# Graph and expert layers on one core: the products of the sort's second order move from GpSimd to ScalarE

**Profiler page.** One profiled execution on the slowest core, in us unless ns is written; L12 is line 12 of the kernel. 1 busy time (PEld: TensorE's weight loads), 2 busy tenths in 40 slices (PEclk: granted clock), 3 DMA queues, 4 the chain that ended last, 5 costly groups with the idle time before them and its releaser, 6 DMA issues. The chain is left out here.

```text
span 5975.0 us, 72487 instructions
## 1 busy us (share of the span) xinstructions
PE 4121.4 (69%) x17820; PEld 3225.2 (54%) x17821; DVE 3711.5 (62%) x7395; ACT 866.9 (15%) x2417; POOL 3062.1 (51%) x2845
## 2 busy tenths in 40 slices
PE   6577777666666666666673399999257776666549
PEld 3377674544444544444453288888145555444437
DVE  8999996666666666666675011111467777777741
ACT  0233331000000400000033022222110000000602
POOL 0266665777776277777732400000557777776111
PEclk8899998898998898998997699999679999898869
DMA  4200002333333233333321222211423333332330
GB/s 158 62 1 0 0 0 79 104 103 104 103 103 93 72 102 104 103 103 103 103 68 49 99 84 70 91 66 60 147 87 93 91 91 94 92 94 78 116 120 19
DMA packets 251961, 494.35 MB, mean 83 GB/s; under 512 B 61557, under 2 KB 145184, under 8 KB 251840
## 3 DMA queue, kind: packets, MB, share of 16 engines
q0 software_dynamic: 125632, 344.11, 19.3%
q1 hardware_dynamic: 125120, 147.87, 7.4%
q10 hardware_dynamic: 1088, 1.05, 0.1%
HBM read 486.30 MB, written 90.68 MB: 97 GB/s over the span
## 5 line engine op out<-in xcount | busy, mean ns | idle before, releaser
L978 PE MATMUL sum_sums<-sum_got,sum_onehot 128*128 x7104 | 1981.3, 432 | 1072.3 <-DVE acc L1179 646.2
L978 PEld LDWEIGHTS sum_sums<-sum_got,sum_onehot 128*128 128x128 f32 x7104 | 1452.6, 214 | 1582.5 <-issue 1366.0
L1179 DVE TENSOR_TENSOR acc<-acc,sum_sums 128x257 f32 (+1 forms) x3552 | 1497.3, 422 | 888.4 <-PE sum_sums L978 407.6
L913 POOL DMA_INDIRECT sum_got<-xn,edge_row x1568 | 1574.3, 1004 | 616.8 <-issue 460.6
L913 POOL DMA_INDIRECT sum_got<-h,edge_row x784 | 759.7, 969 | 361.3 <-issue 238.5
L1136 DVE TENSOR_TENSOR sum_onehot<-iota,edge_local 128x512 f32<-128x512 f32 x900 | 616.2, 685 | 6.9 <-PEq L2350 6.8
L1706 POOL DMA_INDIRECT moe_out_c_got<-moe_out,place_i x98 | 96.4, 984 | 880.6 <-PEq L1664 851.0
L1937 DVE TENSOR_TENSOR moe_f_y<-moe_f_ps_y,moe_b 128x256 f32<-128x256 f32 x112 | 42.4, 420 | 704.9 <-PE moe_f_ps_y L1872 704.9
L1872 PE MATMUL moe_f_ps_y<-xb,moe_f_hT 128*128 128x256 f32 x1792 | 428.7, 382 | 0.0
L1856 PE MATMUL moe_f_ps_h<-moe_f_xT,xb 128*128 128x256 f32 x1792 | 424.9, 380 | 0.0
L250 POOL TENSOR_TENSOR acc<-acc,edge_row 128x686 f32<-128x686 f32 x112 | 230.5, 2058 | 334.5 <-DVE acc L494 334.5
(11 more groups left out here) (489 smaller groups left out, 4246.0 us busy)
## 6 DMA issues: line engine op xcount, KB each, us to landing
xb<-in_L_ffn_W SPq DMA_DIRECT2D x112, 1024.0 KB
sum_got<-xn,edge_row POOLq DMA_INDIRECT x1568
moe_in<-acc SPq DMA_DIRECT2D x28, 512.0 KB, 7.4
moe_f_xin<-moe_in SPq DMA_DIRECT2D x56, 256.0 KB
moe_out<-moe_f_y SPq DMA_DIRECT2D x56, 256.0 KB
xn<-xb SPq DMA_DIRECT2D x14, 896.0 KB, 6.7
sum_got<-h,edge_row POOLq DMA_INDIRECT x784
h<-xb SPq DMA_DIRECT2D x7, 896.0 KB, 4.0
```

The costliest lines, as they stand in the source:

```text
L913: pool.indirect_dma_start(got[:, c % SU, 0:D], None, source, bass.IndirectOffsetOnAxis(ap=p.edge_row[:, c:c + 1], axis=0)).then_inc(s_got[ ...
L978: mm = nc.tensor.matmul(sums[k % 2][j], onehot[:, (k % QUARTERS) * HALF + j, :], flat(got[:, bass.ds(where[n % PLAN], 1), :]), start=True, ...
L1179: v.tensor_tensor(a, a, sums[k % 2][j], ALU.add).then_inc(s_added[j], 1)
```

**Old kernel.**

| What | Time |
|---|---|
| median of 3 runs | 5978.69 us (5974.65 to 5981.84) |
| the profiled execution's own time | 5976.92 us |
| its span in the profile | 5975.0 us |
| placing loop in the trace (first one-hot to last copy) | 237.55 to about 898.3 us |

**Computes.**

```python
# x (6250, 256), src and dst (100000,) int, edge_weight (100000,)
neigh = x[col];  agg = segment_sum(neigh, row, num_segments=n)          # first graph layer, row = src, col = dst
...
gathered = edge_weight[:, None] * node_states[edge_src]                 # second graph layer
aggregate = segment_sum(gathered, edge_dst, num_segments=n)
```

**Modification.** GpSimd makes only the product of order 0. ScalarE makes both products of order 1, column by column: for each of a batch's seven columns one activation scaled by the record and one scaled by the weight. TensorE waits for GpSimd's semaphore in order 0 and for ScalarE's in order 1.

```diff
@@ gpsimd
-                        for k in range(2):
-                            pool.wait_ge(s_col[k], n + 1)
-                            nc.gpsimd.tensor_tensor(scaled(k, slot, 0), col_hot[k][slot], wide(edge_rec[k][:, at], GC),
-                                                    ALU.mult).then_inc(s_value[k], 1)
+                        pool.wait_ge(s_col[0], n + 1)
+                        nc.gpsimd.tensor_tensor(scaled(0, slot, 0), col_hot[0][slot], wide(edge_rec[0][:, at], GC),
+                                                ALU.mult).then_inc(s_value, 1)
@@ scalar, weigh(i, h, b)
                 for j in range(BATCH):
                     at = bass.ds(2 * GC * i + GC * h + BATCH * b + j, 1)
-                    last = nc.scalar.activation(scaled(1, slot, 1)[:, j, :], col_hot[1][slot][:, j, :], ACT.Copy,
-                                                scale=weight[:, at])
+                    for f, value in enumerate((edge_rec[1], weight)):
+                        last = nc.scalar.activation(scaled(1, slot, f)[:, j, :], col_hot[1][slot][:, j, :], ACT.Copy,
+                                                    scale=value[:, at])
                 last.then_inc(s_scaled, 1)
@@ tensor, place()
                                 pe.wait_ge(s_lane[k], n + 1)
-                                pe.wait_ge(s_value[k], n + 1)
-                                if k:
-                                    pe.wait_ge(s_scaled, n + 1)
+                                pe.wait_ge(s_scaled if k else s_value, n + 1)
```

More of the change, by code:

```diff
@@ L195, in sort_edges_and_normalize @@
         s_pool, s_small = s("s_pool"), s("s_small")
-        s_lane, s_col, s_value, s_placed, s_whole = (
-            [s(f"{name}{k}") for k in range(2)] for name in ("s_lane", "s_col", "s_value", "s_placed", "s_whole"))
-        s_scaled = s("s_scaled")
+        s_lane, s_col, s_placed, s_whole = (
+            [s(f"{name}{k}") for k in range(2)] for name in ("s_lane", "s_col", "s_placed", "s_whole"))
+        s_value, s_scaled = s("s_value"), s("s_scaled")
         s_seen, s_tools, s_mask, s_counted, s_full, s_excl, s_base, s_again, s_rank, s_pos = (
```

**Outcome.** Run time went down by 1.6%.

The changed kernel takes 5878.06 us (median of 8 runs, 5871.11 to 5881.25) where the kernel before takes 5976.29 us (median of 8 runs, 5970.84 to 5981.84). The ratio is 0.9835, with a 95% interval of 0.9824 to 0.9845: 98 us less, between 93 and 105.

A forecast was written before the change was run, and what follows sets the result against it. The prediction took VectorE to bound the placing loop before and after the change. 112 x 1.14 = 128 us saved, less about 15 us given back, left about 113 us gained: 5866 us, range 5846 to 5910.

The forecast's parts named there:

- VectorE and GpSimd take turns: In the sort's placing loop, each GpSimd product costs VectorE about 1.14 us; its one-hot takes 2.00 instead of 0.87 us.
- The batch of 4.71 us: In the steady placing loop, VectorE's batch was to be 2.92 + 1.78 = 4.71 us, after 5.85 us before.
- VectorE still sets the pace: In the placing loop, ScalarE's fourteen columns (about 3.9 us) and TensorE's 4.3 us stay below VectorE's 4.71 us.
- The prediction's way to a slower kernel: ScalarE's placing-loop columns come every 0.42 us, fourteen take 5.9 us, kernel about 6000 us; chance of slower 0.03.
- 128 us: Loss of time in the placing loop before deductions: 112 batches x 1.14 us.
- 1 to 2 us for each end of a group: Given back at the eight groups' ends, where ScalarE's copies wait for later last matmuls: 1 to 2 us a group.
- 2 us for a longer tail: Given back behind the placing loop's last batch: the tail grows by 2 us.
- something for TensorE's clock: In the placing loop, slow stretches of TensorE's clock are less well hidden; part of about 15 us given back together.

The follow-up runs named there:

- both edits that keep its loop: The changed kernel with a second, unread GpSimd product per batch, 5992.10 us; and the changed kernel with ScalarE making only the seven record products, 5861.19 us.

**Why the prediction was right, and where it was off.**

**The main cause.** The kernel gained 98 us because GpSimd makes one product fewer per batch, and each product beside the one-hot of the columns costs VectorE, which sets the pace, about 1.14 us. The batch went from 5.85 to 4.71 us. That GpSimd's engine time alone does this, and no dependence on its output, is shown: with a second product put back that reads a constant and the records, writes to a spare tile and that nothing on another engine waits for, the batch was 5.85 us and the kernel took 5992 us, no faster than before.

**VectorE and GpSimd take turns.** The prediction read this from durations: 0.87 us for the one-hot alone, 2.00 us beside a product, and an end 0.72 us after the product's end. The batch of 4.71 us that it worked out from them is the one that was measured. The Trainium skill states it in SBUF — State Buffer, section "SBUF: two separate sides": the pair of ports that VectorE and GpSimd share is "an exclusive lock, not a bandwidth split", which a VectorE operation with two inputs from SBUF takes against a GpSimd operation that reads SBUF. The trace agrees: the 2.00 us are a wait and then 0.72 of the usual 0.86 us, and they are the same when the two engines work on different tiles. The turns cost GpSimd time too, which the prediction didn't look at. Its products' least, median and most, in ns, in the kernel before:

```profile
L250 POOL TENSOR_TENSOR acc<-acc,edge_row x112: 1330/2017/7350, 238.6 to 888.6; 128x686 f32<-128x686 f32 x112
```

The 1.33 us are those of products made while VectorE stood idle, and the steady 2.02 us hold a wait for VectorE. The 7.35 us are the loop's first product: it was in flight from 238.62 us while VectorE worked without a pause up to 244.78, and ended 1.19 us after that. Why it was held through all of this, when in the steady loop GpSimd gets its turn between two operations of VectorE, stays open.

**VectorE still sets the pace.** Right in the steady loop: ScalarE's fourteen columns and TensorE's matmuls fit under 4.71 us. The prediction's way to a slower kernel, ScalarE's products 0.42 us apart and so 5.9 us for the fourteen of a batch, did not come: they come every 0.27 us (302.24, 302.51, 302.78), although their scales come from two tiles in turn. The Trainium skill's ScalarE: Activation LUTs, section "What ACT_TABLE_LOAD costs", gives 186 ns plus 0.833 ns per element plus 93 ns for a scale read from a tile, and an overlap of 93 ns with the next; an estimate from it for 98 elements is 361 ns each, 268 ns apart. The trace agrees, with a median of 361 to 363 ns and a distance of 0.27 us.

**The size of the gain.** The prediction counted 128 us, 1.14 us for each of 112 batches. The first batches, which wait for first products and matmuls, don't run at the contended pace, so without the stalls told below the batches brought 123.5 us; with 20.9 us of stalls, 102.6 us are left from the first batch's start to the last one's.

**What was given back.** Here lay the step that was mis-sized: the prediction took off 1 to 2 us for each end of a group, 2 us for a longer tail behind the last batch, and something for TensorE's clock, about 15 us in all. The mechanism was right: ScalarE waits for the last matmuls ahead of its copies, is late with the next products, and has little slack to catch up. The size was 20.9 us at the ends of groups alone, because at three of the seven inner ends ScalarE's loop turns round, and it starts 2.3 to 2.4 us after its copy there. TensorE then stands for over 5 us, its granted clock falls to 0.50, and VectorE loses 5.1 to 5.5 us. With the loop written out these three stalls fell to 1.96, 1.80 and 0.27 us, the other four rose from 4.9 to 7.3 us together, and the sum fell to 11.3 us. That is 1.6 us an end, what the prediction counted; the other 9.6 us are the turn of the loop, which it had left out. With the copy also moved behind two batches of the next group all stalls were gone and the kernel took 5855 us. The gap was in the trace of the kernel before too (2.42 us at the first turn), ahead of ScalarE's first product behind a turn, but there VectorE's 5.85 us hid it. The tail did not grow: from the start of the last batch to the last copy it went from 11.9 to 10.9 us, since the last matmuls of the kernel before happened to run at the low clock (4.24 us); that the tail's 2 us were not lost is luck.

**What stays open.** The placing loop of the profiled run is 103.6 us shorter (102.6 us and 1.0 us of tail), within the measured 93 to 105 us; the forecast was 113 us for the kernel and 5866 us, 12 us below the median. The median run lies 7 us above the profiled one, and no trace shows where. How the stalls divide between ScalarE's lateness and the low clock was not tried apart; in the changed kernel ends in the middle of the body cost 0.46 us where TensorE's matmuls took 2.56 us and about 2 us where they ran slower.

**What to carry to other kernels.**

When an elementwise operation on VectorE takes much longer in the steady loop than in the first iterations, see whether it ends a fixed time after a GpSimd operation: then GpSimd's work may be charged to VectorE. Moving it to ScalarE paid here, though ScalarE does it in smaller pieces, because these fit into the new batch (about 3.9 of 4.71 us). Before doubling an engine's work, look at what that engine does at the ends of groups and at turns of its loop: a late start that costs nothing while another engine is slower becomes a stall when that engine gets faster. A copy-out that waits for the last results of a group can be put behind the first work of the next group, where its wait is over before it comes, if the next group sums into another place, as it does here.

**What the runs showed of the hardware.**

ScalarE starts again 2.3 to 2.6 us after the end of its last instruction where a loop of a few hundred instructions turns round, in the kernel before, in the changed one and in both edits that keep its loop, although the one-hot that it needs has long been made; with the loop written out it goes on at once (0.23 us from start to start). What it does in that time isn't shown. TensorE's granted clock fell to 0.50 at the three ends where TensorE stood for 5.25 to 5.33 us. Behind gaps of 2.7 to 2.8 us it fell only sometimes: the matmuls behind a gap of 2.79 us ran at their usual 2.56 us at one end, and those behind 2.71 us took 4.24 us in the kernel with ScalarE's loop written out. In the kernel before it fell behind shorter ones too, in every seventh batch for long stretches (303.14, 344.07 and 384.99 us), while the batches between, with the same gap of 1.10 us, ran at full clock:

```profile
303.14 4.24 PE L347 MATMUL sort_placed<-sort_mask,sort_ranks 128*128 128x196 f32 x14 [1.10 <-POOL sort_mask L250]
...
314.83 2.56 PE L347 MATMUL sort_placed<-sort_mask,sort_ranks 128*128 128x196 f32 x14 [1.10 <-POOL sort_mask L250]
```

There the slow matmuls cost nothing, since VectorE's 5.85 us a batch hid them. With the copy put behind the next group's second batch the gaps stayed at 0.6 us, and the clock did not fall from the first batches to the loop's end.
